# Eight-core transformer megakernel: order of the first loads, of the first items of the first pass, and of the weight casts

### What is the reference?

```python
# layer 0
x = x + 0.5 * ffn(_layernorm(x), w_gate_up, w_down)   # h = silu(gate) * up; 2048 -> 2 x 8192 -> 2048
x = x + tanh(_layernorm(x) @ B.T) @ C.T + D * _layernorm(x)
x = x + 0.5 * ffn(_layernorm(x), w_gate_up, w_down)   # same weights
# layer 1: small matrices (selected low-rank update, selective scan), again three residual steps
```

### What was edited?

X0, X1 and X2 are all loaded through SyncE's queue, one after the other: X1 is issued when X0 has landed, X2 when X1 and the sixth weight tile have. GpSimd issues the first weights when X0 has landed. The waits for the small parameters move from the start to where they are used. The first six items become weight pairs 0, 1, 2 on unit 0, then 0, 1, 2 on unit 1, in place of 0, 0, 1, 1, 2, 2 on units 0 and 1 in turn; the release of the weight tiles (`done2`) and the column of H (`hcol`) follow. On TensorE the statistics of unit 1 are issued in one piece after the first item, and the prologue has 13 slots in place of 18. The third layer norm starts at slot 12 in place of 8. The casts are issued at every fifth slot from slot 30 on.

```diff
     def jp(self, q, r):
         if self.first:
+            if q == 0 and r < 6:
+                return r % 3, r // 3
             return 8 * q + r // 2, r % 2
         return 16 * q + r, 0
+    def hcol(self, q, r):
+        jp, tt = self.jp(q, r)
+        return ((jp % 8) * 2 + tt if self.first else r) * TC
+    def done2(self, jp):
+        return self.n0 + (jp + 4 if jp < 3 else 2 * jp + 2)
...
         def ln(name, start, X, XB, ready, free, dps, dpn):
-            T_.append(Task("lns", start, 16 // dps, L=L[name], X=X, XB=XB,
+            late = 1 if name == "1.1" else 0
+            T_.append(Task("lns", start, 16 // dps, L=L[name], X=X, XB=XB, pe=late,
                            ready=ready, free=free, dps=dps))
-            T_.append(Task("lnn", start, 1 + 16 // dpn, L=L[name], X=X, XB=XB, dpn=dpn))
+            T_.append(Task("lnn", start, 1 + 16 // dpn, L=L[name], X=X, XB=XB, dpn=dpn, pe=-late))
...
-        pro = -18
+        pro = -13
         ln("1.0", pro, P, 0, load(P), [], 4, 4)
-        ln("1.1", pro, Q, 1, load(Q), [], 4, 4)
-        ln("1.2", 8, R, 2, load(R), [], 4, 4)
+        ln("1.1", pro, Q, 1, load(Q), [], 4, 8)
+        ln("1.2", 12, R, 2, load(R), [], 4, 4)
...
     def pe_lns(self, task):
+        if L == 1:
+            for _ in range(4):
+                yield
...
-            if d % p["dps"] == p["dps"] - 1 and d < 15:
+            if d % p["dps"] == p["dps"] - 1 and d < 15 and L != 1:
                 yield
...
     def act(self):
-        for c in range(4):
-            s.dma_start(out=self.X[1][:, c * 2048:(c + 1) * 2048].rearrange("p (a c) -> p a c", a=4),
...
         s.wait_ge(self.s_con, 5)
-        s.wait_ge(self.s_par, 16 * 7)
-        s.activation(self.ACOL, self.ALOG, AF.Exp).then_inc(self.s_ac0, 1)
...
     def act_a(self, task):
+        if U == 0:
+            s.wait_ge(self.s_par, 16 * 7)
+            s.activation(self.ACOL, self.ALOG, AF.Exp).then_inc(self.s_ac0, 1)
...
     def dve(self):
-        v.wait_ge(self.s_par, 16 * 7)
...
     def dve_dx(self, p, nb):
+        v.wait_ge(self.s_par, 16 * 7)
...
     def pool(self):
+        for c in range(4):
+            g.wait_ge(self.s_xl[0][c], 16)
...
-                        n = p.n0 + q * 16 + r
                         jp = 8 * q + r // 2
-                        self.w_pool(w, dr["wgu"][jp], (self.s_gate, n + 2))
-                        self.w_pool(w + 1, dr["wgu"][jp + 64], (self.s_up, n + 2))
+                        self.w_pool(w, dr["wgu"][jp], (self.s_gate, p.done2(jp)))
+                        self.w_pool(w + 1, dr["wgu"][jp + 64], (self.s_up, p.done2(jp)))
...
-                    if sl >= 12 and sl % 2 == 0:
+                    if sl >= 30 and sl % 5 == 0:
                         next(casts, None)
...
     def sp(self):
-        for i, u in ((0, 0), (2, 2)):
+        for i in range(3):
             for c in range(4):
                 q.dma_start(
...
             if i == 0:
...
+            if i < 2:
+                for c in range(4):
+                    q.wait_ge(self.s_xl[i][c], 16)
+            if i == 1:
+                q.wait_ge(self.s_w[5], 16)
```

More of the change, by code:

```diff
@@ L282, in schedule, with background @@
         self.unit_of_f3 = f3
-    def background(self, of):
+    def background(self, of, pe=False):
         slot = self.pro
@@ L291, in background @@
             made = of[task.kind](task) if task.kind in of else None
-            for _ in range(task.n):
+            for _ in range(task.n + (task.p.get("pe", 0) if pe else 0)):
                 if made is not None:
@@ L319, in pe @@
         self.wpe = 0
+        self.wgu = {}
         self.bk = [None] * 8
@@ L325, in pe @@
         bg = self.background({"lns": self.pe_lns, "f": self.pe_f, "a": self.pe_a,
-                              "con": self.pe_con})
+                              "con": self.pe_con}, pe=True)
         for _ in range(-self.pro):
@@ L351, in pe_up @@
         if tt == 0:
-            self.wg = self.w_pe()
-        wg = self.wg
+            self.wgu[jp] = [self.w_pe()]
+        wg = self.wgu[jp][0]
         b = (n % 2) * 2
@@ L362, in pe_up @@
         if tt == 0:
-            self.wu = self.w_pe()
-        wu = self.wu
+            self.wgu[jp].append(self.w_pe())
+        wu = self.wgu[jp][1]
         ps = self.bank(b + 1, self.s_h, n + 1)
@@ L594, in act @@
         s = self.s
-        for c in range(4):
-            s.dma_start(out=self.X[1][:, c * 2048:(c + 1) * 2048].rearrange("p (a c) -> p a c", a=4),
-                        in_=self.dr["res_in"][c * 512:(c + 1) * 512, TC:2 * TC].rearrange(
-                            "(a p) c -> p a c", p=128)).then_inc(self.s_xl[1][c], 16)
         s.wait_ge(self.s_con, 5)
-        s.wait_ge(self.s_par, 16 * 7)
-        s.activation(self.ACOL, self.ALOG, AF.Exp).then_inc(self.s_ac0, 1)
-        s.wait_ge(self.s_ac0, 1)
-        s.mul(self.ACOL, self.ACOL, -1.0).then_inc(self.s_ac, 1)
         bg = self.background({"lns": self.act_lns, "lnn": self.act_lnn, "f": self.act_f,
@@ L693, in act_a @@
         s, U = self.s, task.p["U"]
+        if U == 0:
+            s.wait_ge(self.s_par, 16 * 7)
+            s.activation(self.ACOL, self.ALOG, AF.Exp).then_inc(self.s_ac0, 1)
+            s.wait_ge(self.s_ac0, 1)
+            s.mul(self.ACOL, self.ACOL, -1.0).then_inc(self.s_ac, 1)
         for b in range(2):
@@ L769, in dve_h @@
         v.wait_ge(self.s_up, n + 1)
-        v.tensor_tensor(self.H[:, r * TC:(r + 1) * TC], self.TG[:, (n % 2) * TC:(n % 2 + 1) * TC],
+        c = p.hcol(q, r)
+        v.tensor_tensor(self.H[:, c:c + TC], self.TG[:, (n % 2) * TC:(n % 2 + 1) * TC],
                         self.ps[(n % 2) * 2 + 1][:], OP.mult).then_inc(self.s_h, 1)
@@ L1152, in sp @@
                     out=self.X[i][:, c * 2048:(c + 1) * 2048].rearrange("p (a c) -> p a c", a=4),
-                    in_=dr["res_in"][c * 512:(c + 1) * 512, u * TC:(u + 1) * TC].rearrange(
+                    in_=dr["res_in"][c * 512:(c + 1) * 512, i * TC:(i + 1) * TC].rearrange(
                         "(a p) c -> p a c", p=128)).then_inc(self.s_xl[i][c], 16)
```

### Where does the old version spend its time?

The page is one execution under the profiler, slowest core; times in us unless marked ns, Lnnn a source line. Parts: engine busy times, 40 slices in busy tenths (PEclk is TensorE's granted clock), DMA queues, the critical chain, the costliest instruction groups (busy, mean ns, idle before and its releaser), DMA issues.

```text
span 6583.8 us, 75418 instructions; the slowest of 8 cores (6553.1 to 6583.8 us)
## 1 busy us (share of the span) xinstructions
PE 6108.4 (93%) x27321; PEld 2733.7 (42%) x27877; DVE 1916.9 (29%) x3142; ACT 773.1 (12%) x1199; POOL 321.1 (5%) x405
## 2 busy tenths in 40 slices
PE   4998999999999989999999999999899999999955
PEld 1443444444444434444444444444344444444422
DVE  3321111123211332113443234421531113442155
ACT  1100000002000110001121111200210001120011
POOL 0111000000000000000101001010000000101011
PEclk8999899999999999999999999999999999999977
DMA  5999677773444435443445434454344443445411
GB/s 150 159 178 177 134 153 153 152 155 116 153 154 152 136 120 178 154 153 125 134 138 191 141 123 135 140 189 153 114 133 151 153 154 123 136 139 164 154 47 57
DMA packets 278051, 941.57 MB, mean 143 GB/s; under 512 B 29536, under 2 KB 34272, under 8 KB 276064
## 3 DMA queue, kind: packets, MB, share of 16 engines
q1 hardware_dynamic: 231648, 785.50, 35.9%
q0 software_dynamic: 43936, 147.02, 14.3%
q10 hardware_dynamic: 2112, 4.19, 0.2%
HBM read 932.62 MB, written 138.54 MB: 163 GB/s over the span
## 4 chain that ended last, share of the span: by engine, by line
PE 88%; DVE 4%; issue 4%; DMA 2%; ACT 1%; SPq 1%; DVEq 0%; another core or an unknown queue 0%; POOL 0%; ACTq 0%; POOLq 0%
PE ps L359 26%; PE ps L367 26%; PE ps L401 20%; PE ps L387 6%; DMA WR<-wdn 2%; PE ps L445 2%; PE ps L448 1%; PE ps L430 1%; DVE XB L838 1%; PE ps L586 1%; PE ps L541 1%; PE ps L530 1%; PE ps L415 1%; DVE XB L815 1%; DVE TM L923 1%
## 5 line engine op out<-in xcount | busy, mean ns | idle before, releaser
L359 PE MATMUL ps<-XB,WR 128*128 128x512 bf16 x8029 | 1853.8, 381 | 23.3 <-DVE XB L838 12.0
L367 PE MATMUL ps<-XB,WR 128*128 128x512 bf16 x8023 | 1848.9, 381 | 9.5 <-DMA WR<-wgu 0.6
L401 PE MATMUL ps<-H,WR 128*128 128x512 bf16 x6020 | 1330.5, 379 | 6.9 <-issue 0.5
L359 PEld LDWEIGHTS ps<-XB,WR 128*128 128x128 bf16 x8192 | 800.8, 98 | 993.9 <-issue 63.3
L367 PEld LDWEIGHTS ps<-XB,WR 128*128 128x128 bf16 x8192 | 803.9, 98 | 975.4 <-issue 33.6
L770 DVE TENSOR_TENSOR H<-TG,ps 128x512 bf16<-128x512 f32 x512 | 352.3, 688 | 2940.6 <-PE ps L367 2880.3
L401 PEld LDWEIGHTS ps<-H,WR 128*128 128x128 bf16 x6144 | 600.5, 98 | 727.0 <-issue 4.8
L783 DVE SCALAR_TENSOR_TENSOR X<-ps,X 128x512 f32<-128x512 f32 x640 | 440.4, 691 | 1243.6 <-PE ps L401 954.7
L625 ACT ACTIVATE TG<-ps 128x512 f32<-128x512 f32 x512 | 305.8, 597 | 4197.8 <-PE ps L359 4188.8
L387 PE MATMUL ps<-H,WR 128*128 128x512 bf16 x2006 | 454.9, 387 | 20.8 <-DMA WR<-wdn 18.1
L445 PE MATMUL ps<-XB,ONES 128*128 128x512 bf16 x370 | 143.4, 388 | 224.9 <-DVE XB L815 224.8
(11 more groups left out here) (145 smaller groups left out, 1557.1 us busy)
## 6 DMA issues: line engine op xcount, KB each, us to landing
WR<-wgu_b SPq DMA_DIRECT2D x768, 512.0 KB, 3.3
WR<-wdn_b SPq DMA_DIRECT2D x384, 512.0 KB, 3.3
WR<-wgu POOLq DMA_DIRECT2D x128, 512.0 KB, 7.2
wgu_b<-WR SPq DMA_DIRECT2D x128, 512.0 KB, 7.2
WR<-wdn POOLq DMA_DIRECT2D x64, 512.0 KB, 8.3
wdn_b<-WR SPq DMA_DIRECT2D x64, 512.0 KB, 8.0
WR<-bt_b SPq DMA_DIRECT2D x32, 512.0 KB, 3.2
WR<-ct_b SPq DMA_DIRECT2D x32, 512.0 KB, 3.3
```

The lines of the kernel that those rows point to most:

```text
L359: mm = t.matmul(ps[:], wg[:, k * 128:(k + 1) * 128], XB[:, k * TC:(k + 1) * TC], start=(k == 0), stop=(k == NK - 1))
L367: mm = t.matmul(ps[:], wu[:, k * 128:(k + 1) * 128], XB[:, k * TC:(k + 1) * TC], start=(k == 0), stop=(k == NK - 1))
L401: mm = t.matmul(ps[:], wd[:, ib * 128:(ib + 1) * 128], H[:, ib * TC:(ib + 1) * TC], start=(ib == 0), stop=(ib == 15))
```

### How fast was the old version?

| | before |
|---|---|
| time, median of 3 runs | 6792.45 us (6558.41 to 6974.46) |
| profiled execution: time / span of the slowest core | 6584.85 / 6583.8 us |
| spans of the 8 cores | 6553.1 to 6583.8 us |
| mean granted TensorE clock, core 0 / cores 2 to 7 | 0.977 / 0.980 to 0.981 |
| TensorE / VectorE / ScalarE / GpSimd busy | 93% / 29% / 12% / 5% |
| HBM traffic over the span | 163 GB/s |

### What happened to the run time?

The kernel now needs 1.0% less time.

The changed kernel takes 0.9895 of the time before, 95% interval 0.9853 to 0.9938: 6488.66 and 6490.47 us against 6558.26 and 6558.41, or 69 us less. The lines after are of an execution of the changed kernel on another chip, all of whose cores had 0.982; its slowest core (core 6) spans 6490.5 us.

The account below looks back on a forecast made before the run. The prediction took TensorE, busy for 93% of the span, as the bound. The start's 35 us and the casts' 45 made 80 off 6585, or 70 off the best 6558: about 6490 us, range 6430 to 6720.

Parts of the forecast that it names:

- The sum: Whole kernel: 35 us at the start plus 45 from the casts, 80 off 6585 or 70 off 6558, about 6490 us.
- the likeliest case: Whole kernel: time within 2% of before, chance 0.74; faster by over 2% had 0.22, slower by over 2% 0.04.
- The parameter wait: Start of the first pass: VectorE idles 46.3 us before its first cast, until the last small parameter has landed.
- The size of the start: First pass: earlier normalisation and two 7 us items beside the second one, less the later second-unit statistics, save 35 us.
- the estimate that normalisation begins at about 20 us instead of 52: First unit's normalisation, first pass: with its X loaded alone and no parameter wait, it begins at about 20 us, not 52.
- the landing of one megabyte of X: First loads: one megabyte of X was taken to land in 16.3 us while three queues compete.
- The items of the first unit: TensorE during the second normalisation, some 22 us: two items of 7 us now run beside it, where it had almost nothing.
- The size of the casts: Weight casts, 560 to 770 us: wider spacing removes 18 us of wdn waits and 34 of lowered clock, credited 40 to 50.
- The way to a slower kernel: Fourth weight pair's load and seventh block's wdn loads: waits and lowered clock return, losing the 80 us and 20 more, 6610 us.
- The range: Whole kernel: 6430 to 6720 us, the upper end allowing for the earlier spread, which reached 6974.

### Why was the prediction right in its sum and wrong in its terms and its range?

**The sum.** 6490 us was forecast, as 70 us off the best time before. The executions with a mean granted clock of 0.982 on every core took 6488.66 and 6490.47 us, 69 us less, ratio 0.9895 (0.9853 to 0.9938). It was faster and within 2%, the likeliest case.

**The main cause.** About 60% of the gain is the start: with the casts put back to their old schedule, the rest of the change alone took 46 us off, and the casts' schedule alone 31. Most of the start is the order of the first loads: that order alone, with the waits for the parameters left where they were, took off 33 us. Before, X0, X1 and six f32 weight tiles were loaded at once through three queues, and the four quarters of X0 were ready at 11.8, 22.9, 40.9 and 50.6 us (seen in a kernel in which VectorE no longer waited for the parameters). Loaded alone, they are ready at 8.6, 11.4, 15.6 and 18.6 us. In the changed kernel, core 6:

```profile
8.63 1.43 DVE L831 CAST XB<-X 128x512 bf16<-128x512 f32 x4 [2.38 <-DMA X<-res_in]
11.36 1.43 DVE L831 CAST XB<-X 128x512 bf16<-128x512 f32 x4 [1.29 <-DMA X<-res_in]
15.61 1.43 DVE L831 CAST XB<-X 128x512 bf16<-128x512 f32 x4 [2.81 <-DMA X<-res_in]
18.58 1.44 DVE L831 CAST XB<-X 128x512 bf16<-128x512 f32 x4 [1.54 <-DMA X<-res_in]
```

The Trainium skill, "DMA: Bandwidth & Descriptors", section "Issuing engines are not separate DMA queues", says that transfers started by different engines run on the same 16 DMA engines and interleave. This case agrees: the same X0 was complete at 50.6 us beside two other queues and at 18.6 us without them, and before the change the 16 engines' share of busy time was 0.99 or more from 10 to 50 us.

**The parameter wait.** The prediction named VectorE's 46.3 us of idle time, which ended at the last small parameter, and counted it together with the loads' order. The trace names whatever ended last. With that wait alone taken away the kernel gained 7 us, because X0's last quarter was cast only 2 us ahead of where all casts had begun; with the order of the loads alone it gained 33 us; both together gave 41 us on another chip. So the two were nearly tied at the start before, and only the loads' order frees both: it also brings the parameters forward, to 20.6 us.

**The size of the start.** Forecast: 35 us; measured: 46 us with the start alone. The term that was mis-sized is the estimate that normalisation begins at about 20 us instead of 52. At 52 us the casts began; the normalisation itself came only after them and the statistics, at 66 us, and now begins at 24, as the quarters of X0 are cast while the next ones land. Core 5 before, core 6 after:

```profile
66.33 0.68 DVE L846 TENSOR_TENSOR TM<-X,MT 128x512 f32<-128x512 f32 x1
```

```profile
23.66 0.68 DVE L862 TENSOR_TENSOR TM<-X,MT 128x512 f32<-128x512 f32 x1
```

That is 43 us in place of 32. Every variant gained about what its normalisation began earlier: 9 us for a gain of 7 with the parameter waits moved alone, 33 for 33 with the order of the loads alone, 42 for 41 with both. The estimate also took 16.3 us for the landing of one megabyte of X from a row that mixes X0 with the later X2; X0 alone took 27.9 us. The items of the first unit, which the prediction counted on to fill TensorE during the second normalisation, are the smaller part: without their new order the start gave 41 us. The second normalisation takes as long as before and still paces TensorE's first item on the second unit. The fourth item of the pass ended at 143 us before and at 99 us after.

**The size of the casts.** Forecast: 18 us of waits for the down weights (wdn) and 34 us of lowered clock, credited with 40 to 50. Measured: 31 us with the casts' schedule alone. The step that failed is the one that took 180 us at a granted clock of 0.81 for a cost of the wait on every core. It was read from core 0, the slowest. In the same execution core 5 waited nearly as long for wdn, 15.3 us against 18.1. Core 0 before, core 5 before, and core 6 of the changed kernel, windows:

```profile
600.00:780.00 180.00, 175.15 (x665) 73.27 (x678) 29.01 (x42) 8.36 (x14) 12.77 (x22) 0.82 0.71 149
```

```profile
560.00:600.00 40.00, 27.29 (x103) 10.91 (x101) 5.23 (x8) 1.19 (x2) 3.19 (x5) 0.79 1.01 147
600.00:780.00 180.00, 177.04 (x821) 79.95 (x820) 37.60 (x55) 9.55 (x16) 16.07 (x27) 1.00 0.81 173
```

```profile
560.00:600.00 40.00, 40.00 (x187) 18.09 (x185) 11.52 (x17) 1.20 (x2) 3.70 (x7) 1.00 0.83 166
600.00:780.00 180.00, 180.00 (x835) 81.61 (x834) 34.52 (x50) 10.75 (x18) 18.31 (x32) 1.00 0.84 167
```

Core 5 ran 98 matmuls fewer over these two stretches (103 and 821 against 187 and 835), which at 180 / 835 = 0.216 us each are 21 us, and over the second its clock was back at 1.00. Core 0, at 0.82, issued 678 weight loads from 600 to 780 us where core 5 issued 820; 142 times 0.216 us are 31 us, about what core 0 (6583.8 us) was slower than cores 2 to 7 (6553.1 to 6557.4). The best time of 6558 us did not hold that loss. Of the 10 us between the 21 that these traces account for and the 31 measured, some 8 are that the kernel before took 6565 us on the chip of that measurement, and 6557 on the full-clock die traced here; why it was slower there stays open.

**Luck in the sum.** The start was put 11 us too low, the casts 14 to 24 us too high, and 80 us off 6585 would be 6505: the forecast of 6490 takes 70 off 6558, and gives no row for the 10 us that it drops. That these errors nearly cancelled is luck.

**The way to a slower kernel.** It was feared that the fourth weight pair would come late and that the late casts would hold up the wdn loads of the seventh block. Neither happened: after the first weight tile TensorE waits for no weight load in the first 1350 us, and the loads of the down weights land in 11.4 us where the last casts now lie.

**The range.** Its upper end of 6720 us was the outright miss: the recorded median is 6849.49 us. The step that failed is the sentence that let 6720 allow for the spread of the times before, though the prediction itself quoted 6974 as their highest. Two of four executions of the changed kernel lay at 7208.5 and 7551.83 us, with cores at mean granted clocks down to 0.87 and 0.83; nine of the kernel before on another chip ran from 6564 to 7663 us, with a median of 7335. So the kernel before has a spread of this size too, and nothing here lays it to the change.

### What carries over to other kernels?

A trace names the transfer that ended last, not the one that is to blame: before a wait is credited, ask when the next thing needed would have come, here 2 us earlier, and start first loads in the order in which they are needed. Spread bulk copies that nobody waits for over the whole stretch that has room; here they shared a queue with loads that TensorE waits for, and whether another queue would have served as well was not tried. Read a stall's price from several cores of the profile, since the slowest one may hold a cost that the others do not have.

### What had not been expected

After the waits for the down weights (wdn) a granted clock near 0.81 held for 100 us or more on two cores of a die while others that had waited as long ran at 1.00. With the order of the loads alone changed, cores 4 and 0 waited 12.5 and 16.6 us for wdn; core 4, then core 0, 640 to 680 us:

```profile
640.00:680.00 40.00, 39.73 (x151) 16.58 (x153) 3.44 (x5) 2.39 (x4) 2.64 (x5) 0.81 0.60 130
```

```profile
640.00:680.00 40.00, 40.00 (x187) 18.09 (x185) 4.12 (x6) 3.58 (x6) 3.17 (x6) 1.00 0.65 149
```

Core 4 ended at 6546.2 us and core 0 at 6523.5. In the executions at full clock of the two kernels without the waits, the whole change and the casts alone, the spans of all cores lie within 6 us of each other. That suggests that the waits set it off in some executions. It was not tried by itself: of the kernel before, with the waits, seven of seventeen dies on one chip took 6577 to 6587 us with two cores at 0.976 or 0.977 and the other ten about 6557 at a full clock, and on another chip seven dies had a full clock throughout. So it stays open.
